# Summing the second edge layer in fp32 with the messages as weights, and splitting the node stages anew

**Profiler page.** The page is one execution under the profiler, slowest core; times in us unless marked ns, Lnnn a source line. Parts: engine busy times, 40 slices in busy tenths (PEclk is TensorE's granted clock), DMA queues, the critical chain, the costliest instruction groups (busy, mean ns, idle before and its releaser), DMA issues. The chain is left out here.

```text
span 2449.4 us, 57763 instructions
## 1 busy us (share of the span) xinstructions
PE 1568.4 (64%) x16396; PEld 1401.2 (57%) x16396; DVE 1565.2 (64%) x5587; ACT 830.5 (34%) x2946; POOL 1694.8 (69%) x1398
## 2 busy tenths in 40 slices
PE   4886654555555555555545530005999999997998
PEld 2556654544544545554545530004999999995776
DVE  6995655555555555455555541994999999994554
ACT  3773322222222222222222220331333333333665
POOL 3775888888888888888888885546777777751222
PEclk9996555555555555555555555556999999998999
DMA  3775544444444444444444422465555555524664
GB/s 109 251 246 166 110 77 79 85 72 82 84 72 83 81 76 84 82 76 82 83 73 84 82 24 41 150 207 144 126 127 125 123 127 124 124 68 123 182 183 143
DMA packets 342563, 273.13 MB, mean 112 GB/s; under 512 B 144834, under 2 KB 273514, under 8 KB 342484
## 3 DMA queue, kind: packets, MB, share of 16 engines
q1 hardware_dynamic: 259028, 233.22, 33.4%
q0 software_dynamic: 81536, 38.61, 15.6%
q10 hardware_dynamic: 1920, 0.37, 0.1%
HBM read 206.69 MB, written 65.34 MB: 111 GB/s over the span
## 5 line engine op out<-in xcount | busy, mean ns | idle before, releaser
L1077 POOL DMA_INDIRECT x<-e_sums,e_to x392 | 621.9, 1586 | 126.3 <-issue 118.6
L1312 PE MATMUL bank<-e_parts,e_same 128*128 128x64 bf16 x2940 | 172.8, 241 | 586.6 <-DVE e_parts L1171 586.6
L1264 PE MATMUL bank<-e_window,e_onehot 128*128 128x64 f32 x2352 | 525.3, 423 | 16.6 <-DMA e_window<-wh 16.6
L1264 PEld LDWEIGHTS bank<-e_window,e_onehot 128*128 128x128 f32 x2352 | 511.8, 333 | 16.9 <-DVE e_onehot L1103 16.8
L1062 POOL DMA_INDIRECT e_ends<-wh,e_ids x392 | 426.1, 1087 | 133.3 <-issue 100.6
L1312 PEld LDWEIGHTS bank<-e_parts,e_same 128*128 128x128 bf16 x2940 | 159.4, 129 | 602.7 <-issue 602.7
L789 POOL DMA_INDIRECT e_near_source<-h,e_near_ids x392 | 394.5, 1006 | 128.6 <-issue 91.4
L1210 ACT ACTIVATE e_sq<-e_ends 128x64 f32<-128x64 f32 x784 | 188.6, 242 | 684.3 <-DMA e_ends<-wh,e_ids 684.0
L1135 DVE SCALAR_TENSOR_TENSOR e_prod<-e_ends 128x64 f32<-128x64 f32 x392 | 65.8, 224 | 367.8 <-DMA e_ends<-wh,e_ids 367.8
L899 PE MATMUL bank<-e_near_to_edge,e_near_window 128*64 128x128 f32 x2352 | 155.0, 283 | 195.7 <-DMA e_near_window<-h 195.7
L899 PEld LDWEIGHTS bank<-e_near_to_edge,e_near_window 128*64 128x64 f32 x2352 | 131.1, 140 | 202.1 <-issue 197.1
(11 more groups left out here) (144 smaller groups left out, 2905.6 us busy)
## 6 DMA issues: line engine op xcount, KB each, us to landing
e_window<-wh SPq DMA_DIRECT2D x392, 96.0 KB
e_near_window<-h SPq DMA_DIRECT2D x392, 96.0 KB
e_owners<-ends SPq DMA_DIRECT2D x98, 256.0 KB, 3.0
n_x<-x SPq DMA_DIRECT2D x98, 256.0 KB, 3.0
n_x<-in_x_dram SPq DMA_DIRECT2D x49, 256.0 KB, 2.8
wh<-n_wh SPq DMA_DIRECT2D x49, 256.0 KB, 2.0
x<-n_x SPq DMA_DIRECT2D x49, 256.0 KB, 2.3
e_rel<-rel SPq DMA_DIRECT2D x98, 128.0 KB, 3.4
```

Of the source, the lines that this page charges most:

```text
L1077: pool.indirect_dma_start(out=added_tab, out_offset=bass.IndirectOffsetOnAxis(ap=t.to[s][:, j:j + 1], axis=0), in_=t.sums[s][:, j, :], in_ ...
L1264: last = nc.tensor.matmul(bank[s % 2][:, j * D:(j + 1) * D], onehot, window, start=w == 0, stop=w == WK - 1)
L1312: last = nc.tensor.matmul(bank[6 + s % 2][:, i * D:(i + 1) * D], t.same[s][:, same_block(j, i), :], t.parts[s][:, part, j, :], start=j == ...
```

**Old kernel.**

| what | value |
|---|---|
| median of 3 runs | 2447.28 us (2444.54 to 2448.45) |
| the profiled execution, its own time | 2451.57 us |
| its span in the trace | 2449.4 us |
| PE busy | 1568.4 us (64%) |
| DVE busy | 1565.2 us (64%) |
| ACT busy | 830.5 us (34%) |
| POOL busy | 1694.8 us (69%) |
| PE busy from 1760 to 2220 us (second edge layer) | 446.44 of 460 us |
| DVE busy in the same stretch | 420.61 us |
| ACT, POOL busy in the same stretch | 159.73, 325.61 us |
| PE busy from 2240 to 2260 us (node stage 2) | 20.00 of 20 us |
| DVE busy from 1580 to 1600 us (node stage 1) | 20.00 of 20 us |

**Task.**

```python
h = relu(layernorm(x))                       # node stage 0
x = x + layer0(h, edge_index, ...)           # gather, cosine weights, segment_sum
h = relu(layernorm(x))                       # node stage 1
# layer 1
idx_i, idx_j = dst, src
x_i, x_j = h[idx_i], h[idx_j]
msgs = relu(concat([x_i, x_j], -1) @ mW1 + mb1) @ mW2 + mb2
agg = segment_sum(msgs, idx_i, num_segments=50000)      # fp32
out = relu(concat([h, agg], -1) @ uW1 + ub1) @ uW2 + ub2
x = x + out                                  # node stage 2
```

**Modification.** Second edge layer: the one-hot matrix of nodes becomes fp32 and the moving operand; the fp32 messages are the weights, two tiles at a time into the two halves of a bank's partitions. ScalarE copies the sums out of PSUM (first in its step), TensorE turns them back, and VectorE adds from the turned bank. The three-part split goes away. Node stage 1: the last three of the eight rows of `h` are made by ScalarE, and the clearing of `agg` is cut into 16 pieces that lie between GpSimd's first 16 blocks. Node stage 2: the second matmul likewise takes its matrix as weights, with VectorE copying the result and TensorE turning it back. First edge layer: three VectorE operations are written as scalar_tensor_tensor with a factor of 1.0.

```diff
@@ LayerNorm
+    def act_h(self, act, s, k, part):
+        act.wait_ge(self.rstd_ready, count(s, k))
+        for r in part:
+            last = self.nc.scalar.activation(self.h[s][:, r, :], rows(self.xc[s][:])[:, r, :], ACT.Relu,
+                                             scale=self.rstd[s][:, r:r + 1])
+        last.then_inc(self.h_act_ready, 1)
+
+    def dve_h_of(self, dve, s, k, to):
+        dve.wait_ge(self.rstd_ready, count(s, k))
+        self.nc.vector.scalar_tensor_tensor(self.h[s][:, 0:to], rows(self.xc[s][:])[:, 0:to], 0.0,
+                                            self.rstd[s][:, 0:to].unsqueeze(2).to_broadcast([P, to, D]),
+                                            ALU.max, ALU.mult).then_inc(self.h_ready, 1)
@@ node_phase1
+        SPLIT = R // 2 + 1
...
-                ln.dve_h(dve, s, k)
+                ln.dve_h_of(dve, s, k, SPLIT)
...
-            nc.gpsimd.memset(c["agg"][:], 0.0).then_inc(agg_clear, 1)
-            rounds_of_blocks(pool, [(0, lambda s, k: ln.pool_centre(pool, s, k))])
-            pool.wait_ge(agg_clear, 1)
+            def centre(s, k):
+                pool.wait_ge(ln.mean_ready, count(s, k))
+                if began(k):
+                    pool.wait_ge(ln.h_ready, count(s, k, SLOTS))
+                    pool.wait_ge(ln.h_act_ready, count(s, k, SLOTS))
+                nc.gpsimd.tensor_tensor(rows(ln.xc[s][:]), rows(ln.x[s][:]), by_row(ln.mean[s][:]),
+                                        ALU.subtract).then_inc(ln.xc_ready, 1)
+
+            def clear(s, k):
+                if isinstance(k, int) and k < 2:
+                    i, part = k * SLOTS + s, NB * D // (2 * SLOTS)
+                    nc.gpsimd.memset(c["agg"][:, i * part:(i + 1) * part], 0.0).then_inc(agg_clear, 1)
+
+            rounds_of_blocks(pool, [(0, centre), (0, clear)])
+            pool.wait_ge(agg_clear, 2 * SLOTS)
...
-            rounds_of_blocks(act, [(-2, lambda s, k: ln.act_std(act, s, k)), (0, lambda s, k: ln.act_square(act, s, k))])
+            rounds_of_blocks(act, [(-2, lambda s, k: ln.act_std(act, s, k)), (0, lambda s, k: ln.act_square(act, s, k)),
+                                   (-3, normed)])
@@ NearBuffers
-        self.to_node = bufs("to_node", [P, G, SPAN], 2, BF16)
+        self.to_node = bufs("to_node", [P, G, SPAN], 2)
-        self.msgs, self.left = bufs("msgs", [P, G, D], 2), bufs("left", [P, G, D], 2)
-        self.parts = bufs("parts", [P, 3, G, D], 2, BF16)
+        self.msgs = bufs("msgs", [P, G, D], 2)
+        self.sumsT = bufs("sumsT", [P, G // 2, SPAN], 2)
@@ near_vector (bias also waits for summed of two groups before; leave and low are gone)
-            dve.wait_ge(t.summed, 2 * count(s, k, 1, ESLOTS) + j // 2 + 1)
+            dve.wait_ge(t.flipped, 2 * count(s, k, 1, ESLOTS) + j // 2 + 1)
...
-        here = c["agg"][:, bass.ds(places[s][j], AB * D)]
-        sums = bank[4 + 2 * (s % 2) + j // 2][:, j % 2 * AB * D:(j % 2 + 1) * AB * D]
+        here = c["agg"][:, bass.ds(places[s][j], AB * D)].rearrange("p (b d) -> p b d", d=D)
+        sums = bank[6 + j // 2][:].rearrange("p (b h d) -> p b h d", h=2, d=D)[:, :, j % 2, :]
...
-    rounds_of_blocks(dve, [(-10, place), (-10, of(add, 0)), (-8, bias), (-10, of(add, 1)), (-8, of(to_node, 0)),
-                           (-10, of(add, 2)), (-8, leave), (-10, of(add, 3)), (-8, of(to_node, 2)), (0, ids), (-8, low),
+    rounds_of_blocks(dve, [(-12, place), (-12, of(add, 0)), (-8, bias), (-12, of(add, 1)), (-8, of(to_node, 0)),
+                           (-12, of(add, 2)), (-8, of(to_node, 2)), (-12, of(add, 3)), (0, ids),
                            (-2, of(to_edge, 0)), (-2, of(to_edge, 1)), (-2, of(to_edge, 2))], ESLOTS, GROUPS)
@@ near_scalar (high and mid are gone)
+    def copy_sums(s, k):
+        for pair in range(G // 2):
+            act.wait_ge(t.summed, 2 * count(s, k, 1, ESLOTS) + pair + 1)
+            if has(s, k, 2, ESLOTS):
+                act.wait_ge(t.flipped, 2 * count(s, k, 2, ESLOTS))
+            nc.scalar.copy(t.sumsT[s % 2][:, pair, :], bank[4 + pair][:]).then_inc(t.sumsT_ready, 1)
+
+    rounds_of_blocks(act, [(-10, copy_sums), (-4, copy_ends), (-6, relu)], ESLOTS, GROUPS)
@@ near_tensor
-        for j in range(G):
-            to = bank[4 + 2 * (s % 2) + j // 2]
             for b in range(AB):
-                at = (j % 2 * AB + b) * D
-                for part in range(3):
-                    last = nc.tensor.matmul(to[:, at:at + D], t.to_node[s % 2][:, j, b * P:(b + 1) * P],
-                                            t.parts[s % 2][:, part, j, :], start=part == 0, stop=part == 2)
-            if j % 2:
-                last.then_inc(t.summed, 1)
-
-    rounds_of_blocks(pe, [(-9, sums), (-3, find), (-3, turn), (-7, message), (-5, hidden)], ESLOTS, GROUPS)
+        pe.wait_ge(t.msgs_ready, count(s, k, 0, ESLOTS))
+        if has(s, k, 1, ESLOTS):
+            pe.wait_ge(t.sumsT_ready, 2 * count(s, k, 1, ESLOTS))
+        for pair in range(G // 2):
+            for half in range(2):
+                last = nc.tensor.matmul(bank[4 + pair][half * D:(half + 1) * D, :], t.msgs[s % 2][:, 2 * pair + half, :],
+                                        t.to_node[s % 2][:, 2 * pair + half, :], start=True, stop=True)
+            last.then_inc(t.summed, 1)
+
+    def flip(s, k):
+        for pair in range(G // 2):
+            pe.wait_ge(t.sumsT_ready, 2 * count(s, k, 1, ESLOTS) + pair + 1)
+            if has(s, k, 1, ESLOTS):
+                pe.wait_ge(t.agg_ready, G * count(s, k, 1, ESLOTS))
+            for b in range(AB):
+                last = nc.tensor.transpose(bank[6 + pair][:, b * P:(b + 1) * P], t.sumsT[s % 2][:, pair, b * P:(b + 1) * P],
+                                           c["ident"][:])
+            last.then_inc(t.flipped, 1)
+
+    rounds_of_blocks(pe, [(-9, sums), (-11, flip), (-3, find), (-3, turn), (-7, message), (-5, hidden)], ESLOTS, GROUPS)
@@ edge_vector (first edge layer; leave and low are rewritten in the same way)
-        nc.vector.tensor_tensor(t.msgs[s][:], t.ends[s][:, :, 1, :], a[:, 0, :].unsqueeze(2).to_broadcast([P, G, D]),
-                                ALU.mult).then_inc(t.msgs_ready, 1)
+        nc.vector.scalar_tensor_tensor(t.msgs[s][:], t.ends[s][:, :, 1, :], 1.0, a[:, 0, :].unsqueeze(2).to_broadcast([P, G, D]),
+                                       ALU.mult, ALU.mult).then_inc(t.msgs_ready, 1)
@@ node_phase2
+            def copy_outT(s, k):
+                dve.wait_ge(mlp_done, count(s, k))
+                earlier(dve, flipped, s, k)
+                nc.vector.tensor_copy(outT[s % 2][:], bank[6][:]).then_inc(outT_ready, 1)
+
+            rounds_of_blocks(dve, [(-4, copy_outT), (0, beside), (-1, high), (-4, result)])
...
-                for r in range(R):
-                    last = nc.tensor.matmul(bank[6 + s % 2][:, r * D:(r + 1) * D], hid[s % 2][:, r, :], c["uw2"][:],
+                if has(s, k, 1):
+                    pe.wait_ge(outT_ready, count(s, k, 1))
+                for i in range(2):
+                    last = nc.tensor.matmul(bank[6][i * D:(i + 1) * D, :], c["uw2"][:],
+                                            hid[s % 2][:, i * R // 2:(i + 1) * R // 2, :].rearrange("h r p -> h (r p)"),
                                             start=True, stop=True)
...
-            rounds_of_blocks(pe, [(-1, turn), (-2, first), (-3, second)])
+            def flip(s, k):
+                pe.wait_ge(outT_ready, count(s, k))
+                if has(s, k, 1):
+                    pe.wait_ge(res_ready, count(s, k, 1))
+                for q in range(R // 2):
+                    last = nc.tensor.transpose(bank[7][:, q * P:(q + 1) * P], outT[s % 2][:, q * P:(q + 1) * P],
+                                               c["ident"][:])
+                last.then_inc(flipped, 1)
+
+            rounds_of_blocks(pe, [(-1, turn), (-4, flip), (-2, first), (-3, second)])
```

More of the change, by code:

```diff
@@ L640, in node_phase1 @@
         agg_clear = slots.sem("agg_clear")
+        ln.h_act_ready = slots.sem("h_act_ready")
+        SPLIT = R // 2 + 1
         block = ctx.enter_context(nc.Block())
@@ L646, in store @@
                 sp.wait_ge(ln.h_ready, count(s, k))
+                sp.wait_ge(ln.h_act_ready, count(s, k))
                 base = base_of(s, k)
@@ L673, in _, with normed @@
         def _(pool):
-            nc.gpsimd.memset(c["agg"][:], 0.0).then_inc(agg_clear, 1)
-            rounds_of_blocks(pool, [(0, lambda s, k: ln.pool_centre(pool, s, k))])
-            pool.wait_ge(agg_clear, 1)
+            def centre(s, k):
[11 more added lines that the diff above has]
+            pool.wait_ge(agg_clear, 2 * SLOTS)
         @block.scalar
         def _(act):
-            rounds_of_blocks(act, [(-2, lambda s, k: ln.act_std(act, s, k)), (0, lambda s, k: ln.act_square(act, s, k))])
+            def normed(s, k):
+                if began(k):
+                    act.wait_ge(stored[s], 16 * k)
+                ln.act_h(act, s, k, range(SPLIT, R))
```

(55 more changed lines are left out.)

**Effect.** The edit cost 6.9% of the run time.

The changed kernel takes 2617.77 us (median of 8 runs, 2614.53 to 2622.73), the kernel before 2447.87 us in the same 8 rounds. The ratio is 1.0692, with a 95% interval of 1.0676 to 1.0708: it is slower by 170 us. The profiled execution has a span of 2613.6 us, against 2449.4 us.

What follows compares the result with a forecast made beforehand. It took TensorE to bound the second edge layer and VectorE node stage 1, with a longer loop setting the changed edge step. Edge layer +170 us, node stage 1 -30 us: 2447 + 170 - 30 = 2587 us, range 2530 to 2625 us.

Steps and rivals of the forecast that it cites:

- the loop: Second edge layer: flip, find and turn, message, bias, three adds and four one-hot matrices, back to flip; some 7.0 us a step.
- its larger term: Node stage 1: VectorE making five of eight rows saves 3/8 of 1.18 us in 49 blocks, 21 us.
- VectorE's relief: Second edge layer: VectorE is relieved of two splits of 0.42 us, but doesn't bound.
- the fp32 sums: Second edge layer: four fp32 matmuls replace 48 worth 1.49 us; 2.0 us with overlapping halves, 3.5 us one after the other.
- The transposes: Second edge layer: turning the sums back needs eight transposes, 0.88 us from start to the next matmul.
- 6.65 us of work a step: Second edge layer: TensorE's own work, 5.25 - 1.49 + 2.0 + 0.88 us.
- VectorE's smaller share of `h`: Node stage 1: five of eight rows left to VectorE, claimed to save 21 us.
- the spread memset: Node stage 1: spreading the 21.0 us memset that held the first centring back takes another 10 to 17 us off.
- Node stage 2: Second matmul falls from 1.7 us to 1.3 us, four transposes add 0.44 us: no change.

**Why the prediction was right.**

The kernel became slower by 170 us because TensorE, already busy for 446 of 460 us in the middle of the second edge layer, got more work there, and because the new transposes wait for adds of VectorE that stand behind VectorE's own wait for TensorE: about 146 us and 47 us. With the second edge layer of the change alone the kernel took 2640.27 us against 2446.83 us, a loss of 193 us; with everything but that layer changed it took 2423.19 us, a gain of 24 us. The mechanism of the loss was forecast; the loop was sized 0.2 us a step too short, and in node stage 1 the forecast had the wrong mechanism for its larger term.

**Which engine bounds the layer.** The forecast said that TensorE bounds it, since its matmuls follow one another without a gap, and that VectorE's relief would bring nothing. That held. VectorE's busy time in the layer's middle fell from 421 to 293 of 460 us, and the step (one group of 512 edges, 98 in all) grew from 5.25 to 7.22 us all the same. With VectorE's four adds moved ahead of its bias the kernel took 2573.00 us, and TensorE was busy for 460.00 of 460 us. When in this kernel six of the eight transposes that turn the sums back were left out as well, it took 2506.53 us, 0.68 us less a step for a fall of 0.65 us in the trace: the step follows TensorE's work.

**The price of the fp32 sums.** The forecast put four fp32 matmuls of 512 columns in place of 48 bf16 matmuls worth 1.49 us, and took 2.0 us for them, on the guess that the two halves of 64 weight columns overlap. From their start to the flip they took 1.86 us once the flip no longer waited. With all four in one half of the array they took 3.58 us, and the kernel 2741.44 us, 168 us more than with the adds moved alone: the overlap is real, and the 126 us that the kernel with the adds moved loses would without it be 295 us. The Trainium skill, page "TensorEngine Tiling (Array Packing)", section "Tiling Modes", says that tiles of the array operate independently and can load weights and multiply in parallel; the run with one half agrees, 3.58 us against 1.86 us. Its section "Performance Considerations" names this very exchange, operands swapped so that the narrow one is the weights, together with column tiling, for a moving operand of 64 columns or fewer. Here the exchange was set against bf16 parts, and it cost more than they did: 1.86 us for the four matmuls against 1.49 us for the 48. The page "FP8 and Floating Point Precision" of the Trainium skill, section "TensorE Precision Notes", gives true fp32 four passes through the array; at the granted 2.4 GHz an estimate from it is 512 x 4 / 2.4 GHz = 0.85 us for one matmul, and the run with one half has 3.58 / 4 = 0.90 us. From the rows alone: a record of 512 columns takes 0.43 us at 2.4 GHz, 1032 cycles, two a column, and an fp32 matmul has two records, so four a column. A tile of edges cost 12 bf16 matmuls of 64 columns before, 768 columns in all; now it costs 512 columns four times over, with two tiles side by side, 1024.

**The transposes.** The forecast took 0.88 us for eight; from the flip's start to the find it is 1.03 us. They are the larger part of TensorE's added work, which is 1.03 us of flips, 1.86 - 1.49 = 0.37 us of sums and 0.10 us more between the MLP's first matmul of a step and the sums: 1.5 us on 5.25 us. The forecast had 6.65 us of work a step, and the step with the adds moved measured 6.74 us.

**The loop.** The forecast named the loop flip, find and turn, message, bias, three adds and four one-hot matrices, flip, and put it at 7.0 us. It is 7.22 us. In the edge layer the step of the forecast that was mis-sized is this sum: the flip took 1.03 us instead of 0.88, and message to bias 1.24 us instead of 1.1; VectorE's part was 3.0 us where 3.1 was taken. That the loop is real was shown by moving VectorE's adds ahead of the bias, which changes no work: the step fell to 6.74 us and the kernel to 2573.00 us, 45 us less. So of some 193 us lost in this layer about 47 are the loop (0.48 us, 98 times) and about 146 TensorE's work (1.49 us, 98 times). That VectorE's one-hot matrices would be dearer as fp32 was right: 363 ns each before, 480 ns after, and they lie in the loop. The Trainium skill, page "VectorE: DVE Perf Modes", section "What auto-detection actually checks", has the fastest mode ask for 16-bit elements throughout; the trace agrees in direction, as fp16 in and bf16 out became fp16 in and fp32 out.

**Node stage 1.** The forecast took 30 us off; it was 19 us, and this was the term with the largest relative error. Its two parts, 21 us from VectorE's smaller share of `h` and 10 to 17 us from the spread memset, add up to 31 to 38 us and not to 30. The step that failed is the first one: it let VectorE's operation shrink with its elements, from 1.18 us to 0.74 us. Of the 1.18 us only 0.68 us is the operation's own. In the last three blocks, where GpSimd centres nothing, the operation takes 0.68 us for eight rows and 0.48 us for five. In the other 46 blocks of the kernel before, and in 34 of the kernel after, it runs beside one of GpSimd's centrings. There it ends 0.55 us after the centring with eight rows and 0.35 us after it with five, wherever between 0.28 and 0.43 us after the centring's start it began. So the smaller share saves 0.20 us of the operation, and a block takes 2.41 us instead of 2.55 us. In the first 16 blocks even that is not seen: GpSimd has 1.04 us of centring and 1.40 us of clearing in turn, which makes most blocks there 2.49 us, where they took 2.47 us before. From the first centring to the stage's end it is 128.0 us, against 129.4 us before. The other 17.5 us of the gain are the memset of 21 us that no longer stands ahead of everything: the first centring comes 1.0 us after the stage's start instead of 18.5 us. So the part put at 21 us brought 1.4 us, and the part put at 10 to 17 us brought 17.5 us; that their sum came within 11 us of the forecast is in part luck. That GpSimd's centring holds VectorE's operation is read from the two traces; no run took the centring away.

**Node stage 2.** The forecast was no change: the second matmul 0.4 us cheaper, the new transposes 0.44 us. The stage became 3.6 us shorter, as the matmul came to 1.0 us, 0.7 us cheaper, and the transposes to 0.43 us; 0.14 us a block is left, and at the stage's end the last three flips wait 0.8 us each for VectorE's copy.

The two large errors point the same way, 19 us too little loss in the edge layer and 11 us too much gain in node stage 1. They are nearly all of the 31 us by which the forecast of 2587 us lies below the measured time; the small terms make 6 us the other way, and the medians differ by 6 us more than the two profiled spans. The measured time is inside the range of 2530 to 2625 us, near its upper end.

**What to carry to other kernels.**

Before exchanging a matmul's operands to save work elsewhere, count the streamed columns of both forms on the engine that bounds the stage, and add the transposes that bring the result back: a change that takes two operations off an engine with slack and puts 1.5 us on one without slack loses all of it. When a new wait closes a ring over two engines, add up the ring as well as each engine's work; an order in which the released work comes before the work that waits for this step breaks it for nothing, here 45 us. And before giving part of an operation to another engine, look for a place in the trace where it runs alone: only that time can shrink with its elements, here 0.68 us of 1.24 us.

**What was not expected of the hardware.**

Four fp32 matmuls of 512 columns with 64 weight columns each took the same time whether they alternated between the two halves of the array or came lower, lower, upper, upper (kernels of 2573.00 and 2567.96 us, 1.86 and 1.87 us from the sums' start to the flip), and nearly twice that when all lay in one half (2741.44 us, 3.58 us). Why the order costs nothing stays open. And VectorE's scalar_tensor_tensor lost only 17% of its time, 1181 to 980 ns, when it lost 3/8 of its elements, most of these operations running beside a tensor_tensor of GpSimd, whose end they outlasted by 0.55 and 0.35 us; without that neighbour it went from 0.68 to 0.48 us.
